# Attention block with modulation, one core: one product with ones per group, after VectorE has added the first pair of key tiles to key tile 2 between two DMAs

## The chip, the cores and the metric

One core of one Trainium2 chip runs the whole program. The metric is the device time of one launch in microseconds (us); three runs are given for the kernel before. The engines are TensorE (PE, with its weight loads listed as PEld), VectorE (DVE), ScalarE (ACT), GpSimd (POOL) and SyncE (SP), which here only issues DMAs. POOL issues DMAs of its own.

## The reference, cut to what matters

x is (16, 512, 512) in float32: 16 batches of 512 tokens. Each batch is normalised, modulated with a shift and a scale that come from `silu(cond) @ mod_w + mod_b`, projected to q, k and v for 16 heads of 32 columns, q and k are normalised and partly rotated, and attention, an output projection, a gate and the residual follow.

```python
h = _layernorm(x) * (scale + 1.0) + shift
qkv = (h @ w_qkv).reshape(B, T, 3, H, e).transpose(2, 0, 3, 1, 4)
q, k, v = qkv[0], qkv[1], qkv[2]
q = _apply_rope(_layernorm(q, q_norm_w), position)   # rotates columns 0 to 15 of 32
k = _apply_rope(_layernorm(k, k_norm_w), position)
scores = einsum('bhqe,bhke->bhqk', q, k) / sqrt(e)
attn = softmax(scores, axis=-1)
o = einsum('bhqk,bhke->bhqe', attn, v)
out = x + o.transpose(0, 2, 1, 3).reshape(B, T, D) @ w_out * gate
```

## The kernel before

The work is a pipeline written out by hand. There are 64 token tiles of 128 rows (`NT`) and 64 groups of four heads (`NS`, four groups to a batch). The main loop has one step for each group, s = 0 to 63. In step s the program computes scores and values for group s, the maxima of group s + 1, and, for tiles some steps away, the normalisation, the projections (v of tile s + 4, q and k of tile s + 6) and the output projection of tile s - 5. Each engine has its own list of instructions, in an order fixed by hand, and the engines meet at semaphores. Products in full precision are made of three passes of a high and a low part (`hT_hi` and `hT_lo`, `qk_hi` and `qk_lo`).

**Maxima.** `scores_by_query(g, t)` (L363) writes the scores of query tile t into the PSUM tensors SM and MB (two banks each), and `maxima(g, t)` (L954) reduces them on DVE, two reductions of 1024 columns. There are four such tiles for each group. `transpose_c` (L371) at the start of the next step waits for all of them.

**Scores and values.** `scores_by_key(s, t)` (L393, L397) writes the scores of key tile t with the maxima subtracted into SA and SM, `key_exponentials` (L716 for the SM half, L718 for the SA half) turns them into `probs`, and `weigh_values(s, t)` (L412) multiplies them with the values. `probs` has three buffers: key tile 0 uses buffer 0, key tiles 1 and 3 use buffer 1, key tile 2 uses buffer 2.

**The sums of the exponentials.** They are sums over all 512 keys, so over four tiles and over the 128 partitions of each. `add_keys(s, 1)` on POOL (L1174) issues a DMA that adds buffer 1 to buffer 0 (the first pair), and `add_keys(s, 3)` one that adds buffer 1 to buffer 2 (the second pair). `add_over_keys` (L421) then sums over partitions with a product with ones, once for each pair: the first pair at the end of step s, the second in step s + 1. ACT copies the first result out of MB (`move_first_sum`, L683), DVE adds the second (`add_sums`, L960), and ACT takes the logarithm and the exponential of its negative (L687, L691). Both results pass through a bank of MB, so `scores_by_query` of tile 3 waits for ACT's copy and that of tile 1 for DVE's addition.

**DVE around the turn of a step.** After `maxima(s + 1, 3)` come `normalize_x` (L921, L924), `x_statistics` and `aggregate_x` (L876, L882), `square_sums` (L888) and two `low_qk` (L943), for which `scores_by_query(s + 2, 0)` waits.

**POOL.** In each step: `add_keys(s, 1)`, `scale_o` (L1182), `add_residual` (L1168), two `rotate` of three instructions each (L1155, L1160, L1163), which wait for `normalize_qk` (L931), then `add_keys(s, 3)` and `output_low` (L1187).

Before the loop stand the modulation and the first six tiles, and after it the output projections of the last four tiles (`project_last`, L328) with their gates and residuals (L968, L1127).

## Time and profile before

| | |
|---|---|
| runs of the kernel before, median of 3 | 1816.01 us (1814.66 to 1819.80) |
| the profiled execution, its own time | 1818.37 us |
| its span | 1816.5 us |
| PE, busy share of the span | 93% |
| DVE, ACT, POOL | 69%, 56%, 40% |
| mean granted clock of TensorE | 0.975 |

The shares are means over the whole span: the start (before the loop), 58 steps with projections, and the end have different limits. Busy time of an engine that others do not wait for costs nothing, and a matmul's end is modelled. All times of rows are counted from the start of the span.

### The profile page before, as it was taken

The numbers are of one execution on the slowest core, as the hardware profiler recorded it, in microseconds if no ns is written. First come the engines' busy times: TensorE is split into PE (matmuls) and PEld (weight loads), VectorE is DVE, ScalarE is ACT, GpSimd is POOL, SyncE is SP. The second block draws the span as 40 slices with busy tenths as digits, with TensorE's granted clock in tenths as the row PEclk, the third lists the DMA queues.
The fourth block names the chain that finished last, engine by engine and source line by source line (L and its number), as shares of the span: only waits on it lengthen the run. The fifth ranks groups of instructions, "written<-read, shape, count | busy, mean of one in ns | idle before, by whom it ended". The sixth has DMA issues, their size and how long they took to land.

```text
span 1816.5 us, 32141 instructions
## 1 busy us (share of the span) xinstructions
PE 1691.9 (93%) x12326; PEld 987.8 (54%) x12326; DVE 1248.4 (69%) x1595; ACT 1024.5 (56%) x1544; POOL 721.3 (40%) x708
## 2 busy tenths in 40 slices
PE   5878899999999999999999999999999999998777
PEld 3544455555555555555555555555555555554334
DVE  8666666777777676767777776767777676765443
ACT  3335655655565566556555655665566556655442
POOL 2533244344334434443443444344434434443121
PEclk9879999999999999999999999999999999999888
DMA  6024354545545454655555464555545554544454
GB/s 216 13 47 99 83 133 105 126 107 128 117 105 135 111 132 96 134 117 107 126 119 126 99 137 108 112 121 125 125 102 131 113 115 111 128 99 96 108 116 116
DMA packets 55446, 206.43 MB, mean 114 GB/s; under 512 B 6640, under 2 KB 6640, under 8 KB 38912
## 3 DMA queue, kind: packets, MB, share of 16 engines
q0 software_dynamic: 18432, 134.23, 38.7%
q1 hardware_dynamic: 36864, 70.14, 11.3%
q8 instruction: 102, 1.67, 0.4%
q14 instruction: 48, 0.39, 0.1%
HBM read 53.25 MB, written 16.88 MB: 39 GB/s over the span
## 4 chain that ended last, share of the span: by engine, by line
PE 67%; DVE 21%; issue 6%; ACT 4%; DMA 2%; SPq 0%; POOL 0%; DVEq 0%; ACTq 0%; POOLq 0%
PE SA L393 10%; PE Y L320 10%; DVE cst L954 8%; PE Y L307 8%; PE MB L421 7%; PE O L412 7%; PE SM L363 6%; PE Y L310 6%; PE Y L314 6%; DVE qk_lo L943 4%; ACT probs L716 4%; DVE xin L921 3%; PE SA L397 3%; DVE bn L876 2%; PE SA L297 1%
## 5 line engine op out<-in xcount | busy, mean ns | idle before, releaser
L954 DVE TENSOR_REDUCE cst<-SM 128x2 fp32r<-128x1024 f32 x256 | 313.5, 1225 | 329.1 <-PE MB L363 329.1
L1174 POOL DMA_DIRECT2D probs<-probs x128 | 111.6, 872 | 777.6 <-ACT probs L718 748.8
L716 ACT ACTIVATE probs<-SM 128x1024 f32<-128x1024 f32 x256 | 262.0, 1023 | 260.4 <-PE SM L397 257.8
L954 DVE TENSOR_REDUCE cst<-MB 128x2 fp32r<-128x1024 f32 x256 | 311.4, 1216 | 0.0
L412 PE MATMUL O<-probs,vals 128*32 128x512 f32 x2048 | 277.1, 614 | 0.0
L718 ACT ACTIVATE probs<-SA 128x1024 f32<-128x1024 f32 x256 | 261.0, 1019 | 0.0
L623 ACT ACTIVATE rows<-Y 128x512 f32<-128x512 f32 x123 | 73.5, 598 | 281.5 <-PE Y L314 281.5
L307 PE MATMUL Y<-wqkv_hi,hT_hi 128*128 128x512 f32 x724 | 218.3, 424 | 2.8 <-ACT hT_hi L592 2.8
L310 PE MATMUL Y<-wqkv_hi,hT_lo 128*128 128x512 f32 x724 | 197.8, 396 | 6.2 <-DVE hT_lo L937 6.2
L363 PEld LDWEIGHTS SM<-qk_hi 32*128 32x128 f32 x512 | 50.0, 184 | 270.5 <-issue 80.0
L314 PE MATMUL Y<-wqkv_lo,hT_hi 128*128 128x512 f32 x724 | 195.9, 393 | 0.0
L1160 POOL TENSOR_TENSOR rows<-rows,rope_same 128x512 f32<-128x512 f32 x128 | 166.8, 1304 | 10.0
L363 PE MATMUL SM<-qk_hi 32*128 32x512 f32 x512 | 129.6, 498 | 44.0 <-DVE qk_lo L943 24.4
L310 PEld LDWEIGHTS Y<-wqkv_hi,hT_lo 128*128 128x128 f32 x724 | 137.2, 190 | 38.7 <-DVE hT_lo L937 7.1
L307 PEld LDWEIGHTS Y<-wqkv_hi,hT_hi 128*128 128x128 f32 x724 | 123.0, 190 | 63.1 <-issue 44.3
L393 PE MATMUL SA<-qk_hi 32*128 32x512 f32 x512 | 130.8, 506 | 25.3 <-DVE hT_lo L937 12.4
L1155 POOL TENSOR_TENSOR pair_part<-rows,rope_pair 128x256 f32<-128x256 f32 x128 | 95.6, 747 | 147.0 <-DVE rows L931 137.7
L314 PEld LDWEIGHTS Y<-wqkv_lo,hT_hi 128*128 128x128 f32 x724 | 137.3, 190 | 29.9
L960 DVE TENSOR_TENSOR sum_inv<-sum_inv,MB 128x512 f32<-128x512 f32 x63 | 43.3, 688 | 140.0 <-PE MB L421 140.0
L421 PE MATMUL MB<-probs,ones_r 128*32 128x512 f32 x1016 | 138.0, 616 | 0.2 <-DMA probs<-probs 0.2
L393 PE MATMUL SM<-qk_hi 32*128 32x512 f32 x512 | 131.6, 510 | 0.0
L363 PE MATMUL MB<-qk_hi 32*128 32x512 f32 x512 | 129.4, 502 | 0.0
(197 smaller groups left out, 3466.2 us busy)
## 6 DMA issues: line engine op xcount, KB each, us to landing
probs<-probs POOLq DMA_DIRECT2D x128, 1024.0 KB, 7.7
xin<-in_x_dram SPq DMA_DIRECT2D x62, 256.0 KB, 6.9
xres<-in_x_dram SPq DMA_DIRECT2D x60, 256.0 KB, 2.6
out_dram<-xres SPq DMA_DIRECT2D x60, 256.0 KB, 3.8
shift_scale<-mod_rows SPq DMA_DIRECT2D x15, 512.0 KB, 5.9
gate<-mod_rows SPq DMA_DIRECT2D x16, 256.0 KB, 5.3
probs<-in_L_cond_w_qkv_dram SPq DMA_DIRECT2D x2, 1024.0 KB, 11.3
rows<-in_L_cond_mod_w_dram SPq DMA_DIRECT2D x2, 1024.0 KB, 11.2
```

Source lines behind the costliest of these rows:

```text
L307: pe.matmul(bank, x_hi[:, k, :], wqkv_hi[:, k, cols], start=(k == 0), stop=False)
L310: pe.matmul(bank, x_lo[:, k, :], wqkv_hi[:, k, cols], start=False, stop=False)
L314: mm = pe.matmul(bank, x_hi[:, k, :], wqkv_lo[:, k, cols], start=False, stop=(k == DT - 1))
L320: mm = pe.matmul(bank, o[:, g, :], w[:, g, :], start=(m == 0), stop=(m == 11))
L363: mm = pe.matmul(qm_bank(i), qk_hi[r, g % 2, 0, cols], qk_hi[r, g % 2, 1, :], start=True, stop=True)
L393: pe.matmul(s_bank(i), a[r, ring, 1, cols], c[r, ring, 0, :], start=(a is qk_hi and c is qk_hi), stop=False)
L412: mm = pe.matmul(O[head_rows(i), :], vals[:, b % 2, t, E * h:E * (h + 1)], probs[:, probs_buffer(t), i, :], start=(t == 0), stop=(t == TT ...
L421: mm = pe.matmul(bank[head_rows(i), :], ones_r[:, 0:E].bitcast(F32), probs[:, t, i, :], start=True, stop=True, skip_group_check=True)
L716: act.activation(probs[:, a, 2:4, :], SM[:], ACT.Exp).then_inc(s_exp, 1)
L718: act.activation(probs[:, a, 0:2, :], SA[:], ACT.Exp).then_inc(s_exp, 1)
L954: dve.tensor_reduce(heads[:, 2 * half:2 * half + 2, 0], bank[:], AX.X, ALU.max, negate=True).then_inc(max_out, 1)
L1160: pool.tensor_tensor(r, r, rope_same[:, t, j, :].unsqueeze(1).to_broadcast([P, H, E]), ALU.mult).then_inc(rope_step, 1)
```

## The change

For each group there is one product with ones instead of two. After the first DMA, and after `weigh_values(s, 2)` has read buffer 2, DVE adds buffer 0 to buffer 2 (`add_pair`, 128 x 2048 elements, ahead of `maxima(s + 1, 3)`); the second DMA adds buffer 1 to buffer 2 after that, and `add_over_keys` reads buffer 2 once. ACT's logarithm reads the result straight from MB.

```diff
         ones_r = sb("ones_r", [P, P], F32R)
-        rope_same = sb("rope_same", [P, TT, 2, E])
+        rope_same = sb("rope_same", [P, TT, 2, R])
         rope_pair = sb("rope_pair", [P, TT, 2, R])
...
                 mm.then_inc(pv_step, 1)
 
-            def add_over_keys(g, t, bank):
-
-                pe.wait_ge(first_added if t == 0 else second_added, 16 * (g + 1))
+            def add_over_keys(g, bank):
+
+                pe.wait_ge(second_added, 16 * (g + 1))
                 for i in range(HG):
-                    mm = pe.matmul(bank[head_rows(i), :], ones_r[:, 0:E].bitcast(F32), probs[:, t, i, :],
+                    mm = pe.matmul(bank[head_rows(i), :], ones_r[:, 0:E].bitcast(F32), probs[:, 2, i, :],
                                    start=True, stop=True, skip_group_check=True)
                 mm.then_inc(ones_done, 1)
+
+            def add_last_sums(a):
+                for i in range(HG):
+                    mm = pe.matmul(MB[head_rows(i), 0, :], ones_r[:, 0:E].bitcast(F32), probs[:, a, i, :],
+                                   start=(a == 2), stop=(a == 1), skip_group_check=True)
+                if a == 1:
+                    mm.then_inc(ones_done, 1)
 
             pe.wait_ge(consts, 5)
...
+                    add_over_keys(s - 1, MB[:, 0, :])
                 weigh_values(s, 0)
...
                 scores_by_key(s, 3)
-                if group(s + 1):
-                    pe.wait_ge(max_out, 2 * TT * (s + 1) + 6)
-                add_over_keys(s, 0, MB[:, 0, :])
                 weigh_values(s, 2)
                 if group(s + 1):
                     scores_by_query(s + 1, 3)
                 if tile(s + 6):
                     pe.wait_ge(raw_out, raw_count(s + 6, 0))
                     project(s + 6, 1, Y[:])
-                if s == LAST:
-                    pe.wait_ge(first_summed, NS)
-                    project_last(1, 0, 2)
-                    pe.wait_ge(y_gated, s - 3)
-                    project_last(2, 0, 2)
+            pe.wait_ge(o_low, NT - 4)
+            pe.wait_ge(y_gated, NT - 5)
+            project_out(NT - 5, Y[:], 0, 12)
+
+            pe.wait_ge(pair_added, NS)
+            pe.wait_ge(sum_ln, LAST)
+            add_last_sums(2)
             pe.wait_ge(last_low, 3)
-            for t in range(3):
-                project_last(t, 2, 3)
+            project_last(0, 0, 3)
             weigh_values(LAST, 3)
-            add_over_keys(LAST, 2, SM[:, 0, :])
-            project_last(3, 0, 3)
+            add_last_sums(1)
+            for t in range(1, TT):
+                project_last(t, 0, 3)
             pe.wait_ge(last_low, NG)
             for t in range(TT):
...
+                act.activation(qk_hi[:, g % 2, j, :], MB[:, j, :], ACT.Copy, scale=pass_w[:, j:j + 1]
+                               ).then_inc(qk_high, 1)
 
...
-            def move_first_sum(g):
-                act.wait_ge(ones_done, 2 * g + 1)
+            def log_sums(g):
+                act.wait_ge(ones_done, g + 1)
                 if g > 0:
                     act.wait_ge(o_scaled, g)
                 else:
                     act.wait_ge(parts_out, 3)
-                act.activation(sum_inv[:], MB[:, 0, :], ACT.Copy).then_inc(first_summed, 1)
-
-            def log_sums(g):
-                act.wait_ge(sum_added, g + 1)
-                act.activation(sum_inv[:], sum_inv[:], ACT.Ln).then_inc(sum_ln, 1)
+                act.activation(sum_inv[:], MB[:, 0, :], ACT.Ln).then_inc(sum_ln, 1)
 
             def inverse_sums(g):
                 act.wait_ge(sum_ln, g + 1)
...
+                            act.wait_ge(pair_added, g)
                         else:
                             act.wait_ge(w_low[0], 1)
...
                 key_exponentials(s, 1, 0)
+                if s > 0:
+                    log_sums(s - 1)
                 key_exponentials(s, 1, 1)
                 if s > 0:
-                    log_sums(s - 1)
                     inverse_sums(s - 1)
...
-                if s == LAST:
+                if s - 4 >= 0:
                     output_high(s - 4)
...
             inverse_sums(LAST)
 
...
             def low_qk(g, j):
                 dve.wait_ge(qk_high, 2 * g + j + 1)
-                dve.tensor_tensor(qk_lo[:, g % 2, j, :], MB[:, j, :], qk_hi[:, g % 2, j, :].bitcast(F32),
-                                  ALU.subtract).then_inc(qk_low, 1)
+                dve.scalar_tensor_tensor(qk_lo[:, g % 2, j, :], MB[:, j, :], pass_w[:, j:j + 1],
+                                         qk_hi[:, g % 2, j, :].bitcast(F32), ALU.mult, ALU.subtract
+                                         ).then_inc(qk_low, 1)
...
-            def add_sums(g, bank):
-                dve.wait_ge(ones_done, 2 * g + 2)
-                dve.wait_ge(first_summed, g + 1)
-                dve.tensor_tensor(sum_inv[:], sum_inv[:], bank, ALU.add).then_inc(sum_added, 1)
+            def add_pair(g):
+                dve.wait_ge(first_added, 16 * (g + 1))
+                dve.wait_ge(pv_step, TT * g + 3)
+                dve.tensor_tensor(probs[:, 2], probs[:, 2], probs[:, 0], ALU.add).then_inc(pair_added, 1)
```

DVE's statistics of a tile move from before `low_qk` to after `maxima(s + 1, 0)`; the last tiles' additions are shared with POOL; the rotation multiplies only the 16 rotated columns, and the other columns' weights (`pass_w`) are applied when the q and k parts are made; `output_low` stands ahead of the second DMA.

```diff
             for s in range(LAST + 1):
-                if s > 0 and tile(s + 6):
-                    normalize_x(s + 6)
-                if s > 0 and tile(s + 7):
-                    x_statistics(s + 7)
-                    aggregate_x(s + 7)
-                if s > 0 and tile(s + 5):
+                if tile(s + 5):
                     square_sums(s + 5, 0)
                 if group(s + 1):
                     low_qk(s + 1, 0)
                     low_qk(s + 1, 1)
                     maxima(s + 1, 0)
+                if tile(s + 7):
+                    x_statistics(s + 7)
+                    aggregate_x(s + 7)
 
                 if tile(s + 5):
                     square_sums(s + 5, 1)
-                if s > 0:
-                    add_sums(s - 1, MB[:, 0, :])
                 if group(s + 1):
                     maxima(s + 1, 1)
                 if tile(s + 6):
...
+                add_pair(s)
                 if group(s + 1):
                     maxima(s + 1, 3)
+                if tile(s + 7):
+                    normalize_x(s + 7)
...
-            dve.wait_ge(ld_last, 16 * TT)
             for t in range(TT):
-                n = NT - TT + t
-                apply_gate(n, last_banks[t], last_gated[t])
-                dve.wait_ge(y_gated, n + 1)
-                dve.tensor_tensor(last_res[t], last_res[t], last_gated[t], ALU.add).then_inc(last_added, 1)
+                apply_gate(NT - TT + t, last_banks[t], last_gated[t])
+                if t % 2:
+                    dve.wait_ge(ld_last[t], 16)
+                    dve.wait_ge(y_gated, NT - TT + t + 1)
+                    dve.tensor_tensor(last_res[t], last_res[t], last_gated[t], ALU.add).then_inc(last_added[t], 1)
...
-                pool.tensor_tensor(r, r, rope_same[:, t, j, :].unsqueeze(1).to_broadcast([P, H, E]),
-                                   ALU.mult).then_inc(rope_step, 1)
+                pool.tensor_tensor(r[:, :, 0:R], r[:, :, 0:R], rope_same[:, t, j, :].unsqueeze(1)
+                                   .to_broadcast([P, H, R]), ALU.mult).then_inc(rope_step, 1)
...
             def add_keys(g, t):
                 pool.wait_ge(s_exp, 2 * (TT * g + t) + 2)
-                pool.wait_ge(pv_step, TT * g + t)
+                if t == 1:
+                    pool.wait_ge(pv_step, TT * g + t)
+                else:
+                    pool.wait_ge(pair_added, g + 1)
...
+                if s - 4 >= 0:
+                    output_low(s - 4)
                 if s < LAST:
                     add_keys(s, 3)
-                if s - 4 >= 0:
-                    output_low(s - 4)
-            add_keys(LAST, 3)
             add_residual(LAST - 4)
+            for t in (0, 2):
+                pool.wait_ge(ld_last[t], 16)
+                pool.wait_ge(y_gated, NT - TT + t + 1)
+                pool.tensor_tensor(last_res[t], last_res[t], last_gated[t], ALU.add).then_inc(last_added[t], 1)
 
```

In the start, the modulation weights are loaded first, the first tile's statistics are computed alone, and tiles 4 and 5 are projected earlier. At the end, the last group needs no second DMA (key tile 3 is summed by its own product, `add_last_sums`), and `project_last` goes behind the loop.

```diff
             load_modulation(1)
             load_modulation(0)
             sp.wait_ge(bias_set, 3)
-            for j in range(3):
-                sp.dma_start(bias_rows[j][0:E, :], mod_b[j * D:(j + 1) * D].rearrange("(a n) -> a n", a=1)
-                             .to_broadcast([E, D])).then_inc(ld_modb[j], 16)
-            for n in range(TT):
-                sp.dma_start(x_rows(n), x_t[0, n]).then_inc(ld_first[n], 16)
+            for j in (1, 0):
+                load_bias(j)
+            load_first(0)
+            load_weight(0)
+            for n in range(1, TT):
+                load_first(n)
             load_weight(2)
             load_weight(1)
             load_modulation(2)
+            load_bias(2)
+            for j, w in enumerate((q_norm_w, k_norm_w)):
+                sp.dma_start(pass_w[:, j:j + 1], bass.AP(tensor=w.tensor, offset=w.offset, ap=[[0, HG], [1, E], [1, 1]])
+                             ).then_inc(ld_pass, 16)
             sp.dma_start(wout_raw, w_out.rearrange("(c p) n -> p c n", p=P)).then_inc(ld_wout, 16)
 
             def load_x(n):
...
@@ -470,27 +494,24 @@
             project(1, 2, Y[:])
             pe.wait_ge(raw_out, raw_count(3, 0))
             project(2, 2, MB[:, 0, :])
+            transpose_x(4)
             pe.wait_ge(raw_out, raw_count(3, 1))
             project(3, 2, MB[:, 1, :])
             modulation_parts(2, O[:])
-            transpose_x(4)
             pe.wait_ge(v_out, 2)
             project(4, 0, Y[:])
+            transpose_x(5)
+            pe.wait_ge(v_out, 3)
+            project(4, 1, MB[:, 0, :])
             pe.wait_ge(parts_out, 3)
             pe.matmul(O[0:NB, :], sel, parts_sb[:, 2, :], start=True, stop=True).then_inc(mod_product, 1)
+            pe.wait_ge(v_out, 4)
+            project(5, 0, MB[:, 1, :])
             transpose_qk(0, 0)
             transpose_qk(0, 1)
-            pe.wait_ge(raw_out, raw_count(4, 0))
-            project(4, 1, Y[:])
-            scores_by_query(0, 0)
-            transpose_x(5)
-            pe.wait_ge(raw_out, raw_count(4, 1))
-            project(5, 0, Y[:])
-            scores_by_query(0, 1)
-            pe.wait_ge(raw_out, raw_count(5, 0))
             project(5, 1, Y[:])
-            scores_by_query(0, 2)
-            scores_by_query(0, 3)
```

## Rows read from the trace of the kernel before

**Rows 1.** The page: busy time of each engine

```profile
PE 1691.9 (93%) x12326; PEld 987.8 (54%) x12326; DVE 1248.4 (69%) x1595; ACT 1024.5 (56%) x1544; POOL 721.3 (40%) x708
```

**Rows 2.** One step: us, busy of PE, PEld, DVE, ACT, POOL; clock, DMA share, GB/s

```profile
1005.00:1031.30 26.30, 25.62 (x194) 15.03 (x193) 18.89 (x24) 15.72 (x25) 11.17 (x11) 1.00 0.49 108
```

**Rows 3.** Timeline, PE: start, length, line, what ended a wait

```profile
992.36 0.50 PE L393 MATMUL SA<-qk_hi 32*128 32x512 f32 x2
...
998.16 0.50 PE L393 MATMUL SA<-qk_hi 32*128 32x512 f32 x2
...
1001.15 0.50 PE L363 MATMUL SM<-qk_hi 32*128 32x512 f32 x2
...
1003.53 1.07 PE L314 MATMUL Y<-wqkv_lo,hT_hi 128*128 128x512 f32 x4
...
1004.44 0.46 PE L371 MATMUL SA<-ident_r,cst 128*128 128x128 f32 x4
...
1008.44 0.49 PE L363 MATMUL SM<-qk_hi 32*128 32x512 f32 x2 [0.46 <-DVE qk_lo L943]
...
1012.95 1.06 PE L421 MATMUL MB<-probs,ones_r 128*32 128x512 f32 x8
...
1018.67 0.49 PE L393 MATMUL SA<-qk_hi 32*128 32x512 f32 x2
...
1019.83 1.06 PE L412 MATMUL O<-probs,vals 128*32 128x512 f32 x8
...
1021.11 0.50 PE L363 MATMUL SM<-qk_hi 32*128 32x512 f32 x2 [0.22 <-ACT probs L716]
```

**Rows 4.** Timeline, DVE: the last reduction of a step's maxima

```profile
1002.85 1.22 DVE L954 TENSOR_REDUCE cst<-MB 128x2 fp32r<-128x1024 f32 x1
```

**Rows 5.** Chain that ended last, around 1005 us

```profile
1007.11 1.29 DVE qk_lo L943 x2
```

**Rows 6.** Timeline, POOL: the first two of the six instructions of the rotations

```profile
996.15 0.75 POOL L1155 TENSOR_TENSOR pair_part<-rows,rope_pair 128x256 f32<-128x256 f32 x1 [1.62 <-DVE rows L931]
...
996.98 1.29 POOL L1160 TENSOR_TENSOR rows<-rows,rope_same 128x512 f32<-128x512 f32 x1
```

**Rows 7.** Timeline, POOL and DVE, around 152 us

```profile
152.00 0.74 POOL L1155 TENSOR_TENSOR pair_part<-rows,rope_pair 128x256 f32<-128x256 f32 x1
152.83 3.21 POOL L1160 TENSOR_TENSOR rows<-rows,rope_same 128x512 f32<-128x512 f32 x1
...
152.34 2.55 DVE L1106 TENSOR_TENSOR wout_lo<-oT,wout_hi 128x2048 fp32r<-128x2048 f32 x1
```

**Rows 8.** Groups by line: count, busy us and mean ns, idle before

```profile
L943 DVE TENSOR_TENSOR qk_lo<-MB,qk_hi 128x512 fp32r<-128x512 f32 x128 | 82.4, 682 | 11.7 <-ACT qk_hi L657 11.7
...
L924 DVE SCALAR_TENSOR_TENSOR xin<-xin,rstd,shift_scale 128x512 f32<-128x512 f32 x60 | 46.2, 770 | 2.1
...
L1028 DVE TENSOR_TENSOR wqkv_lo<-probs,wqkv_hi 128x2048 fp32r<-128x2048 f32 x1 | 2.3, 2292 | 0.5 <-ACT wqkv_hi L586 0.5
```

**Rows 9.** The line L1174 (both DMAs of a group): all 128

```profile
DMA to landing us min/median/max: 6.9/7.7/9.6
```

**Rows 10.** PE alone, a stretch of 3 us: busy us, granted clock, DMA share, GB/s

```profile
173.00:176.00 3.00, 3.00 (x24) 0.50 1.06 226
```

**Rows 11.** Chain that ended last: first instruction of the loop, a transfer near the end

```profile
101.74 0.72 PE SA L371 x4
...
1794.05 7.48 DMA probs<-probs
```

**Rows 12.** Timeline, PE: instructions behind waits of over 1 us, outside the full steps

```profile
173.00 0.79 PE L393 MATMUL SA<-qk_hi 32*128 32x512 f32 x2 [2.57 <-DVE hT_lo L937]
...
176.56 0.50 PE L363 MATMUL SM<-qk_hi 32*128 32x512 f32 x2
...
1698.00 0.50 PE L393 MATMUL SA<-qk_hi 32*128 32x512 f32 x2 [1.42 <-DVE cst L954]
...
1708.76 0.79 PE L393 MATMUL SA<-qk_hi 32*128 32x512 f32 x2 [1.42 <-DVE cst L954]
```

More of the change, by code:

```diff
@@ L815, in _ @@
                     square(s + 6, 0)
-                if 0 <= s - 4 and s < LAST:
-                    output_high(s - 4)
             log_sums(LAST)
@@ new lines, in first_statistics, with first_inverse_roots @@
+            def first_statistics(m):
+                a, b = FIRST_TILES[m]
+                for n in range(a, b):
+                    dve.wait_ge(*((ld_first[n], 16) if n < TT else (ld_x[n % 2], 16)))
+                    dve.bn_stats(bn[:, n % TT, :], x_rows(n)).then_inc(first_stat[m], 1)
+                dve.wait_ge(first_stat[m], b - a)
+                for n in range(a, b):
+                    dve.bn_aggr(first_stats[:, n, :], bn[:, n % TT, :]).then_inc(first_stat[m], 1)
+            def first_inverse_roots(m):
+                a, b = FIRST_TILES[m]
+                half, work, root = half_var[:, a:b], newton[:, a:b], first_rstd[:, a:b]
+                dve.wait_ge(first_stat[m], 2 * (b - a))
+                dve.tensor_scalar(half, first_stats[:, a:b, 1], EPS, -0.5, ALU.add, ALU.mult
+                                  ).then_inc(first_step[m], 1)
+                dve.wait_ge(first_guess[m], 1)
+                dve.tensor_tensor(work, root, root, ALU.mult).then_inc(first_step[m], 1)
+                dve.wait_ge(first_step[m], 2)
+                dve.tensor_tensor(work, work, half, ALU.mult).then_inc(first_step[m], 1)
+                dve.wait_ge(first_step[m], 3)
+                dve.scalar_tensor_tensor(root, work, 1.5, root, ALU.add, ALU.mult).then_inc(first_step[m], 1)
@@ L894, in inverse_roots @@
                 done = NEWTON * (n - 2)
-                if n >= TT and tile(n):
-                    dve.wait_ge(x_stats, 2 * (n - TT) + 2)
+                if n >= FT and tile(n):
+                    dve.wait_ge(x_stats, 2 * (n - FT) + 2)
                 dve.wait_ge(ss_done, 2 * (n - 1))
```

180 lines of the change are left out of this document (84 added, 96 removed).

## The prediction

> **What bounds the kernel now.** I read four views in this order. The page first: PE is busy 93% of the span, DVE 69% [rows 1]. Then one step by itself: of 26.30 us PE is busy 25.62 at a granted clock of 1.00, which is the upper level of 2.4 GHz, DVE 18.89, POOL 11.17 [rows 2]. So in a full step PE has 0.68 us left, and everything taken off PE seems to pay. The timeline tells where that holds. From `scores_by_key(s, 3)` at 998.16 to `scores_by_query(s + 1, 3)` at 1001.15 there are 2.99 us, with the first product with ones between; the same pair for tile 2, without it, takes 1021.11 - 1018.67 = 2.44, and what ends the wait there is ACT's exponential [rows 3]. The next place is the turn of the step. PE ends its projection at 1003.53 + 1.07 = 1004.60, and DVE ends the maxima for which `transpose_c` waits at 1002.85 + 1.22 = 1004.07 [rows 3, 4]. So DVE is only half a microsecond ahead of PE here. Behind it DVE is late: `low_qk` ends at 1007.11 + 1.29 = 1008.40, PE waits 0.46 us for it, and it lies on the chain that ended last [rows 3, 5]. The reader is to see two chains that run side by side, PE's own and one through maxima, normalisation and `low_qk`. A full step takes 1018.67 - 992.36 = 26.31 us [rows 3], and there are 58 steps with projections.
>
> **Removed from PE.** One of the two products with ones, and with it the wait for ACT's copy. By the two distances above, `scores_by_query(s + 1, 3)` follows 0.55 us sooner, not the whole length of the product, because the exponential that frees SM holds it back as at tile 2.
>
> **Added to DVE.** `add_pair` is a `tensor_tensor` of 128 x 2048 in float32 with both inputs in SBUF. The one of that shape takes 2.29 us [rows 8]. It waits for `weigh_values(s, 2)`, which starts 1.16 us after `scores_by_key` and lasts 1.06 (as at 1018.67 and 1019.83, rows of tile 2 [rows 3]). From 998.16 that is 1000.38, and with 0.05 for the semaphore (PE follows `low_qk`'s end at 1008.40 by 0.04) DVE could start at 1000.43. Queued behind it is `maxima(s + 1, 3)`, and for that wait `transpose_c`, the transpositions of q and k, and so the whole next step. The two reductions cost 1.22 us each [rows 4], and DVE instructions in a row overlap by 0.08 (two `low_qk` of 0.68 take 1.29 [rows 5, 8]), so 2.36 for both. Without any hindrance they would end at 1000.43 + 2.29 - 0.08 + 2.36 = 1005.00, 0.93 us later than now.
>
> **What POOL does to it.** Two instructions that both need SBUF operands in this way don't run together. At 152 us POOL's L1155 runs until 152.74; a DVE addition of just this shape starts at 152.34 and ends at 154.89, which is 2.15 us after POOL's end; and POOL's next, begun at 152.83, takes 3.21 us where it takes 1.29 elsewhere, so it starts in earnest when DVE is done [rows 6, 7]. What is POOL at in the changed step at 1000.43? The two rotations begin at 996.15 and are six instructions. The changed kernel's are all of 256 columns, 0.74 to 0.75 us with gaps of 0.08 (one of 0.15 between the rotations). The sixth would run from 996.15 + 5 x 0.745 + 4 x 0.08 + 0.15 = 1000.35 to 1001.09. It starts 0.08 us ahead of the addition. So I take it that the addition is held until 1001.09 and ends at 1003.24, and the maxima end at 1003.24 - 0.08 + 2.36 = 1005.52: 1.45 us later than 1004.07. The bounds are these two, 0.93 and 1.45; I take the upper, by a margin of 0.08 us that a small shift turns round.
>
> **Given back behind the maxima.** From the end of the maxima to `scores_by_query(s + 2, 0)` it is now 1008.44 - 1004.07 = 4.37 us. The statistics and their aggregation leave this chain. `low_qk` becomes a `scalar_tensor_tensor`, 0.77 by the nearest row for 0.68, twice [rows 8]. Then DVE is no longer the later one: PE's own work from `transpose_c` at 1004.44 to 1008.44 is 4.00 us less its wait of 0.46 [rows 3], so 3.54 after the maxima plus 0.05. I take 3.55 (some of it was a short wait for ACT, now free), 0.82 less than 4.37. ACT's logarithm in place of DVE's addition lets `scores_by_query` of tile 1 go some 0.05 sooner. The bounds of what is given back are 0.78 and 0.95.
>
> **The full step** is 1.45 - 0.82 - 0.05 = 0.58 us longer. In the first five of the 58 steps nothing stands at POOL (no output projection yet, a longer wait elsewhere), so for those 0.93 - 0.87, about 0.05. 53 x 0.58 + 5 x 0.05 = 31 us. The five steps without projections have PE waiting for the maxima already, and no rotation: 0.93 - 0.05, 5 x 0.9 = 4.5 us.
>
> **At nothing.** POOL's shorter rotation (1.29 to 0.75 us, twice) lies behind what PE waits for; it costs something only where it meets DVE. `output_low` ahead of the second DMA: the output projection needs it a step later. The first DMA starts 0.6 us later, since ACT's logarithm stands ahead of the second exponential; it lands within 6.9 to 9.6 us, median 7.7 [rows 9], and between key tile 1's exponentials and tile 3's lie two of the step's four parts, some 13 of 26.3 us. The second DMA has less cover than it had. It is issued when the addition (1003.24) and the `output_low` held behind it (1.15 us more, as L1160 after 154.89 [rows 7]) are done, near 1004.6, 0.9 us ahead of the maxima's end. Its reader, the product with ones, comes 3.55 + (1012.95 - 1008.44) = 8.06 us after that end [rows 3]. 8.96 against a median of 7.7: covered, but not for the longest, 9.6. SP's loads and stores keep their order.
>
> The Trainium skill has a rule that speaks against this place of the DMA. SBUF — State Buffer, § SBUF: two separate sides, says that GpSimd can't write the descriptors of a DMA it issues while DVE holds the shared ports, and that the transfer then waits. Rows 7 show the ports held between instructions, and no row here shows it for a DMA. It makes the rival on the DMA below likelier and changes no term of the sum.
>
> **Start and end.** The loop begins at 101.74 us [rows 11]. The modulation weights no longer wait behind a load of 1 MB, but normalised tiles meet the same split of the weights on POOL, and tile 4's transposition now stands ahead of a projection. The gain is at most one such load (7.7 by the DMAs of 1 MB [rows 9]), the loss at most a projection's three passes of about 1 us [rows 3]; I take -2. At the end a DMA of 7.48 us leaves the chain [rows 11], while `project_last` work that lay inside the last step goes behind it; I take -7, between -10 and -3.
>
> **Sum.** 31 + 4.5 - 2 - 7 = +26 us on the profiled execution's own 1818.4, so 1844; the median of the runs lies 2.4 us under it: 1842. Rounded, **1840**.
>
> **The rivals.** (a) *The addition is not held by POOL* (not slower). If the sixth rotation instruction starts 0.1 us later, or the addition is ready 0.1 us sooner, DVE goes first. Then a full step changes by 0.93 - 0.87, about 0.05: 58 x 0.05 + 4.5 - 9 = -2, so 1814 against the median. For it: the margin is no more than the scatter of such rows. Against it: POOL goes on with `output_low` at once, so a POOL that is faster doesn't help; only a slower one does. It decides from an instruction of 0.77 us on, in place of 0.745. With the far ends of start and end, 1804 to 1822.
> (b) *The clock falls.* PE would wait from 1004.60 - 0.55 = 1004.05 to 1005.57, 1.5 us in every step, where now it hardly waits. Behind waits of 1.42 us the clock was once at its upper level (at 1698.00, matmuls of 0.50 us) and once at 1.2 GHz (at 1708.76, 0.79 us); behind one of 2.57 us the granted clock was 0.50 for 3 us [rows 10, 12]. There, `scores_by_key` to `scores_by_query` took 176.56 - 173.00 = 3.56 in place of 2.44, 1.1 us, and what follows loses some more, 1.4 in all. In half of 53 steps that is 37 us more: 1877. For it: the length of the wait. Against it: at 1708.76 a further wait stood just before, and in my step the 3 us before it are all work.
> (c) *The second DMA comes late.* If descriptors wait for the two `normalize_x` instructions, each of 0.77 us [rows 8], it lands up to 1.5 us later, 0.3 us too late on the median: with a scatter like that of rows 9 some 0.4 a step, 53 x 0.4 = 21 us: 1861.
>
> **How the numbers follow.** Forecast 45%, own range 1825 to 1855; (a) 25%; (b) 22%; (c) 8%. The range goes from 1806, which leaves out the lowest tenth or so of (a) with a better start, to 1882, beyond which lies a part of (b). About 0.3%, 5.4 us, is what a measurement of this kernel can tell from no change, so 1810.6 to 1821.5 is the middle. Of (a) 0.10 lies below it, 0.14 in it and 0.01 above; of the forecast 0.02 and 0.03, should start and end bring more than I took: faster 0.12, same 0.17, slower 0.71.
>
> **What would show it.** In the changed profile: a full step of 26.9 us; a wait of PE at `transpose_c` of about 1.5 us put down to the maxima; `add_pair` at 2.8 us where POOL's L1163 or its like stands, 2.3 in the early steps; hardly a wait for `low_qk` any more; `scores_by_key` to `scores_by_query` of tile 3 at 2.44; a granted clock of 1.00 in the full steps; no wait of PE at the product with ones; a loop that begins near 100 us. Wrong would be: `add_pair` at 2.3 throughout (then a), a granted clock under 1.00 in the full steps (b), waits on the DMA (c), or a start that moved by over 8 us.

## The result

The changed kernel takes 1863.0 us, median of four runs (1860.9 to 1865.4); the kernel before took 1815.3 beside it (1811.9 to 1819.8). The ratio is 1.0262, 95% interval 1.0234 to 1.0289: slower. The forecast was 1840, with a range from 1806 to 1882. The profiled execution took 1864.56, with a span of 1862.8.

### The profile page after: what moved, and what is told of

It is laid out like the page before. It is cut to its first block, busy times and chain, and to the rows that moved or that the text cites. A ratio compares the mean times of both kernels' runs of the same rounds, so it can differ in the third digit from the quotient of the medians.

```text
span 1862.8 us, 31019 instructions
## 1 busy us (share of the span) xinstructions
PE 1649.4 (89%) x11822; PEld 970.5 (52%) x11822; DVE 1354.9 (73%) x1604; ACT 1002.6 (54%) x1484; POOL 751.6 (40%) x709
## 4 chain that ended last, share of the span: by engine, by line
PE 69%; DVE 19%; ACT 7%; issue 4%; DMA 1%; SPq 0%; DVEq 0%; ACTq 0%; POOLq 0%
PE SA L410 12%; PE Y L339 9%; DVE cst L972 9%; PE Y L326 7%; PE O L429 7%; DVE probs L978 7%; ACT probs L732 7%; PE Y L329 6%; PE Y L333 6%; PE SM L380 5%; PE MB L438 3%; PE MB L361 3%; PE SA L414 3%; PE SA L388 2%; PE SA L316 1%
## 5 line engine op out<-in xcount | busy, mean ns | idle before, releaser
L972 DVE TENSOR_REDUCE cst<-SM 128x2 fp32r<-128x1024 f32 x256 | 312.6, 1221 | 266.1 <-PE MB L380 266.1
L1195 POOL DMA_DIRECT2D probs<-probs x127 | 109.5, 863 | 806.0 <-ACT probs L734 730.4
L972 DVE TENSOR_REDUCE cst<-MB 128x2 fp32r<-128x1024 f32 x256 | 310.7, 1214 | 0.0
L429 PE MATMUL O<-probs,vals 128*32 128x512 f32 x2048 | 281.5, 623 | 0.0
L978 DVE TENSOR_TENSOR probs<-probs 128x2048 f32<-128x2048 f32 x64 | 166.2, 2597 | 144.1 <-PE O L429 137.6
L380 PEld LDWEIGHTS SM<-qk_hi 32*128 32x128 f32 x512 | 53.5, 185 | 279.5 <-issue 152.1
L329 PE MATMUL Y<-wqkv_hi,hT_lo 128*128 128x512 f32 x716 | 193.6, 392 | 0.4 <-DVE hT_lo L954 0.4
L333 PE MATMUL Y<-wqkv_lo,hT_hi 128*128 128x512 f32 x716 | 191.3, 389 | 0.0
L1208 POOL TENSOR_TENSOR o_lo<-oT,o_hi 128x512 fp32r<-128x512 f32 x60 | 185.6, 3094 | 8.2 <-ACT o_hi L695 8.2
L380 PE MATMUL SM<-qk_hi 32*128 32x512 f32 x512 | 130.7, 496 | 51.3 <-ACT probs L732 41.9
L410 PE MATMUL SA<-qk_hi 32*128 32x512 f32 x512 | 130.0, 504 | 24.4 <-DVE cst L972 12.0
L333 PEld LDWEIGHTS Y<-wqkv_lo,hT_hi 128*128 128x128 f32 x716 | 134.6, 188 | 28.3
L410 PE MATMUL SM<-qk_hi 32*128 32x512 f32 x512 | 130.8, 507 | 0.0
L380 PE MATMUL MB<-qk_hi 32*128 32x512 f32 x512 | 130.5, 506 | 0.0
L388 PE MATMUL SA<-ident_r,cst 128*128 128x128 f32 x256 | 35.7, 266 | 104.0 <-DVE cst L972 104.0
```

The source lines that it names most:

```text
L329: pe.matmul(bank, x_lo[:, k, :], wqkv_hi[:, k, cols], start=False, stop=False)
L333: mm = pe.matmul(bank, x_hi[:, k, :], wqkv_lo[:, k, cols], start=False, stop=(k == DT - 1))
L380: mm = pe.matmul(qm_bank(i), qk_hi[r, g % 2, 0, cols], qk_hi[r, g % 2, 1, :], start=True, stop=True)
L410: pe.matmul(s_bank(i), a[r, ring, 1, cols], c[r, ring, 0, :], start=(a is qk_hi and c is qk_hi), stop=False)
L429: mm = pe.matmul(O[head_rows(i), :], vals[:, b % 2, t, E * h:E * (h + 1)], probs[:, probs_buffer(t), i, :], start=(t == 0), stop=(t == TT ...
L972: dve.tensor_reduce(heads[:, 2 * half:2 * half + 2, 0], bank[:], AX.X, ALU.max, negate=True).then_inc(max_out, 1)
```

## The profile after

The page's row of busy times, and the window of one full step, with its columns as in [rows 2]:

```profile
PE 1649.4 (89%) x11822; PEld 970.5 (52%) x11822; DVE 1354.9 (73%) x1604; ACT 1002.6 (54%) x1484; POOL 751.6 (40%) x709
```

```profile
1005.77:1032.91 27.14, 25.03 (x185) 14.82 (x185) 20.69 (x25) 15.48 (x23) 11.99 (x11) 1.00 0.57 126
```

PE has less to do, as intended, and the step is longer all the same: beside 25.03 us of work there are now 2.1 us of idle time, where [rows 2] had 0.68. The timeline of PE says where it sits (only the rows that the text uses; dots mark what is left out):

```profile
1005.77 0.54 PE L388 MATMUL SA<-ident_r,cst 128*128 128x128 f32 x4 [1.46 <-DVE cst L972]
...
1007.14 0.50 PE L410 MATMUL SA<-qk_hi 32*128 32x512 f32 x2
...
1009.58 0.50 PE L380 MATMUL SM<-qk_hi 32*128 32x512 f32 x2 [0.23 <-ACT probs L732]
...
1014.09 1.07 PE L438 MATMUL MB<-probs,ones_r 128*32 128x512 f32 x8
...
1025.59 0.49 PE L410 MATMUL SA<-qk_hi 32*128 32x512 f32 x2
...
1026.72 1.06 PE L429 MATMUL O<-probs,vals 128*32 128x512 f32 x8
...
1028.02 0.50 PE L380 MATMUL SM<-qk_hi 32*128 32x512 f32 x2 [0.23 <-ACT probs L732]
...
1032.91 0.54 PE L388 MATMUL SA<-ident_r,cst 128*128 128x128 f32 x4 [1.44 <-DVE cst L972]
```

L410 is `scores_by_key`, L429 `weigh_values`. `transpose_c` (L388) waits 1.46 and 1.44 us for the maxima; in [rows 3] it didn't wait. The scores by query (L380) no longer wait for `low_qk` but for ACT, and the product with ones (L438) waits for nothing. The two engines that make the wait, first DVE (the addition L978 and the last maxima L972), then POOL (the sixth rotation instruction L1181 and `output_low` L1208), by the timeline:

```profile
1027.92 2.66 DVE L978 TENSOR_TENSOR probs<-probs 128x2048 f32<-128x2048 f32 x1 [2.17 <-PE O L429]
1030.51 1.21 DVE L972 TENSOR_REDUCE cst<-SM 128x2 fp32r<-128x1024 f32 x1
1031.64 1.21 DVE L972 TENSOR_REDUCE cst<-MB 128x2 fp32r<-128x1024 f32 x1
```

```profile
1027.71 0.73 POOL L1181 TENSOR_TENSOR rows<-rows,pair_part 128x256 f32<-128x256 f32 x1
1028.40 3.33 POOL L1208 TENSOR_TENSOR o_lo<-oT,o_hi 128x512 fp32r<-128x512 f32 x1
```

DVE stood idle for 2.17 us until the product with key tile 2 (L429) ended, then added, and only then came the last maxima. The addition ends 1030.58 - 1028.44 = 2.14 us after POOL's last rotation instruction, and POOL's next takes 3.33 us.

So it is in 52 of the 53 full steps. In one, POOL and DVE are shown to start together, and DVE goes first: its addition takes 2.29 us, POOL's sixth rotation instruction 2.89, the wait of PE is 1.07 us, and the step is 1195.32 - 1168.56 = 26.76 us long. DVE, POOL, PE:

```profile
1190.70 2.29 DVE L978 TENSOR_TENSOR probs<-probs 128x2048 f32<-128x2048 f32 x1 [1.97 <-PE O L429]
```

```profile
1190.70 2.89 POOL L1181 TENSOR_TENSOR rows<-rows,pair_part 128x256 f32<-128x256 f32 x1
```

```profile
1195.32 0.54 PE L388 MATMUL SA<-ident_r,cst 128*128 128x128 f32 x4 [1.07 <-DVE cst L972]
```

The chain that ended last now goes through this place:

```profile
1000.77 2.68 DVE probs L978
1003.45 2.28 DVE cst L972 x2
```

Measured from one `transpose_c` to the next, the time went here (us; the first and last row run from the start and to the end of the span, and "forecast" is the prediction's figure for the difference):

| stretch | before | after | difference | forecast |
|---|---|---|---|---|
| start of the loop | 101.74 | 102.77 | +1.0 | -2 |
| first 5 steps | 138.90 | 143.42 | +4.5 | +0.25 |
| 53 full steps | 1396.88 | 1437.48 | +40.6 (26.36 to 27.12 each) | +31 |
| 5 steps after them | 129.23 | 133.09 | +3.9 | +4.5 |
| from the last `transpose_c` | 49.75 | 46.04 | -3.7 | -7 |

## The experiments

Times are medians, ratios are to the kernel before, run beside them (medians of 1810.9 to 1814.7 us), with their 95% interval. "Step" is the mean of the 53 full steps (26.36 before, 27.12 after).

**The same additions, one wait fewer.** In the changed kernel the exponential of the next group's key tile 0 always writes buffer 0, so the sum has to stand elsewhere, in key tile 2's buffer, and that can't be written before the product with key tile 2 has read it. Here the target is the other one, and the two buffers swap roles from group to group:

```diff
-        return 1 if t % 2 else t
+        return 1 if t % 2 else (t + 2 * (g % 2)) % 4
...
-                dve.wait_ge(pv_step, TT * g + 3)
-                dve.tensor_tensor(probs[:, 2], probs[:, 2], probs[:, 0], ALU.add).then_inc(pair_added, 1)
+                dve.wait_ge(s_exp, 2 * (TT * g + 2) + 2)
+                a = probs_buffer(g, 0)
+                dve.tensor_tensor(probs[:, a], probs[:, a], probs[:, 2 - a], ALU.add).then_inc(pair_added, 1)
```

> The changed kernel with one difference: the first pair is summed in the buffer of key tile 0, and VectorE adds key tile 2 to it there (it reads key tile 2's buffer instead of writing it); buffers 0 and 2 change places from group to group, so that the exponential of the next group's key tile 0 has a buffer that is free. The work of each engine is the same. The addition then doesn't wait for the product of the values with key tile 2, only for the exponentials of key tile 2 and the first DMA. My theory (the step is paid by where the addition stands, behind that product and ahead of the last maxima, not by its length): the addition starts at about 1025.8 instead of 1027.92, ends by 1028.5 before the last scores by query are there, the wait of 1.46 us before the transposition of the maxima goes, a full step takes 25.7 us instead of 27.12, and the kernel about 1780 us (1770 to 1795), faster than both kernels. Rival one (VectorE's 2.66 us more per step cost what they cost wherever they stand): 1855 to 1865. Rival two (VectorE and GpSimd get in each other's way in the new place and stretch the addition past the last scores): 1800 to 1830.

1765.97 us, ratio 0.9747 (0.9724 to 0.9769), step 25.59: 4 us below the expected range. This is 97 us less than the changed kernel and 47 less than the one before. PE, DVE and POOL by the timeline:

```profile
1005.81 0.46 PE L388 MATMUL SA<-ident_r,cst 128*128 128x128 f32 x4
```

```profile
1000.17 2.43 DVE L979 TENSOR_TENSOR probs<-probs 128x2048 f32<-128x2048 f32 x1
1003.07 1.23 DVE L972 TENSOR_REDUCE cst<-SM 128x2 fp32r<-128x1024 f32 x1 [0.47 <-PE MB L380]
```

```profile
999.71 0.74 POOL L1182 TENSOR_TENSOR rows<-rows,pair_part 128x256 f32<-128x256 f32 x1
1000.59 2.61 POOL L1174 TENSOR_TENSOR pair_part<-rows,rope_pair 128x256 f32<-128x256 f32 x1
```

The addition still meets POOL and stretches POOL's next instruction to 2.61 us, but it ends 0.47 us ahead of the scores for the last maxima, and PE doesn't wait at L388. Work of the same size costs next to nothing here.

**That wait put back.** The same kernel with one line more:

```diff
                 dve.wait_ge(s_exp, 2 * (TT * g + 2) + 2)
+                dve.wait_ge(pv_step, TT * g + 3)
```

> The kernel of the run alternate (pair summed in key tile 0's buffer, buffers 0 and 2 changing places) with one wait put back: VectorE's addition waits for the product of the values with key tile 2, which it no longer needs. If this wait is the price, as my theory has it, the addition starts again when that product ends, the wait before the transposition of the maxima is back at 1.0 to 1.5 us, the step at 27.0 to 27.2 us and the kernel at 1855 to 1868 us. If the gain of alternate came from something else (which buffers are read and written, the DMA's place), it stays near 1766.

1866.79 us, ratio 1.0307 (1.0290 to 1.0324), step 27.15.

```profile
1005.87 0.54 PE L388 MATMUL SA<-ident_r,cst 128*128 128x128 f32 x4 [1.46 <-DVE cst L972]
```

The whole loss is back with one wait, so the choice of buffers by itself had no part in the gain. The wait also puts off the second DMA, which is issued behind the addition; that this doesn't cost, the row of L438 above shows, where PE waits for nothing.

**No addition, and half of it.** In the first, DVE adds only in the last group, and the waits of others on the addition are replaced by those on the DMA and on the product; in the second, it adds two of the four heads. Both leave out part of the sums, so their outputs are not the attention's, and a small constant stands under the logarithm. The core of each edit:

```diff
-                add_pair(s)
+                if s == LAST:
+                    add_pair(s)
```

> The changed kernel without the pair addition in all groups but the last (the sums then hold key tiles 2 and 3 alone, and a small constant is added to them under the logarithm), all waits of the others on it replaced by the ones on the DMA and the product. It prices the addition as a whole. My theory: nothing of it but its delay of the last maxima costs, so the step is 25.5 to 25.7 us as in alternate, where the addition is made but hidden, and the kernel 1762 to 1772 us. If the addition also costs where it is hidden (VectorE busier, GpSimd held), this is faster than alternate by over 10 us.

```diff
-                dve.tensor_tensor(probs[:, 2], probs[:, 2], probs[:, 0], ALU.add).then_inc(pair_added, 1)
+                dve.tensor_tensor(probs[:, 2, 0:2], probs[:, 2, 0:2], probs[:, 0, 0:2], ALU.add).then_inc(pair_added, 1)
```

> The changed kernel with the pair addition over two of the four heads (1024 instead of 2048 columns; the small constant under the logarithm as in no_add). My theory (the addition stands on the path from the product with key tile 2 to the last maxima): it takes 1.15 to 1.3 us instead of 2.66, the wait of 1.46 us before the transposition falls by that to 0.0 to 0.2, and the step to 25.6 to 25.9 us: 1768 to 1790. If a fixed cost or GpSimd's hold make most of it, the wait falls by less than 1 us and the time stays above 1810.

Without it 1761.33 us, 0.9722 (0.9707 to 0.9736), step 25.55: within 5 us of the kernel that makes the addition and hides it, and 1 us below the expected range. The step of the two is the same within 0.05 us; the 5 us lie mostly outside the full steps. With half of it 1792.40 us, 0.9896 (0.9881 to 0.9911), step 26.09, by 2 us above the expected range, since the addition, held by POOL here too, took 1.61 us and not 1.3:

```profile
991.45 1.61 DVE L978 TENSOR_TENSOR probs<-probs 128x1024 f32<-128x1024 f32 x1 [2.17 <-PE O L429]
```

```profile
995.39 0.54 PE L388 MATMUL SA<-ident_r,cst 128*128 128x128 f32 x4 [0.41 <-DVE cst L972]
```

It is 1.05 us shorter than 2.66, and PE's wait falls by the same 1.05, from 1.46 to 0.41. So as long as PE waits there, the addition lies on the path with its whole length.

**Two products kept, the rest of the change too.** The sums are made as before in all groups but the last (the edit restores those functions and their waits, and it puts `output_low` behind the second DMA again; its core):

```diff
+                    add_over_keys(s, 0, MB[:, 0, :])
                 weigh_values(s, 2)
...
-                add_pair(s)
+                if s == LAST:
+                    add_pair(s)
```

> The changed kernel with the sums of the kernel before in all groups but the last: two products with ones per group, ScalarE's copy of the first, VectorE's addition of 512 columns, no pair addition, the second DMA not waiting for VectorE, and GpSimd's output_low behind it. The other parts stay: the shorter rotation, VectorE's order, the lead in and the tail. My theory: the pair addition is what costs, so this takes the time before or a little less: start +1, full steps as before (26.36) or up to 0.3 less, end -3.7, 1795 to 1816 us. Rival (the reordering of VectorE and ScalarE costs by itself): 1830 or more.

1794.06 us, 0.9911 (0.9887 to 0.9934), step 26.10: 1 us below the expected range. So the other parts of the change, but for the place of `output_low`, are worth 0.26 us a step, and the new sum with `output_low` ahead of the DMA costs 27.12 - 26.10 = 1.02. In its better place (alternate) the two together gain 26.10 - 25.59 = 0.51. How much of that is the sum's, this run doesn't say: the last experiment below has the sum in its better place and `output_low` behind the DMA as here, and its step is 26.21, so there the new sum gains nothing. The two products with `output_low` ahead of the DMA were not run.

**What stands at POOL.** Two edits: half of the rotation goes behind the second DMA, and the multiplication by the table has its old width (with the tables and copies of the kernel before).

```diff
                     rotate(s + 5, 0)
-                    rotate(s + 5, 1)
...
                     add_keys(s, 3)
+                if tile(s + 5):
+                    rotate(s + 5, 1)
```

> The changed kernel with GpSimd's second half of the rotation (three instructions of 0.73 us) moved behind the second DMA, so that GpSimd runs nothing with two streams while the pair addition starts. If the 0.37 us by which the addition is longer in full steps (2.66 instead of 2.29) come from GpSimd's instructions beside it, the addition takes 2.29 us, each full step loses up to 0.37 us, and the kernel takes 1843 to 1850 us. If the 2.66 us have another cause, the addition stays at 2.66 and the kernel at 1863. What could spoil it: the three instructions then meet the work ahead of the low parts of q and k and lengthen that by up to 0.7 us; then low_qk ends later than before and the time is 1863 or more.

```diff
-                pool.tensor_tensor(r[:, :, 0:R], r[:, :, 0:R], rope_same[:, t, j, :].unsqueeze(1)
-                                   .to_broadcast([P, H, R]), ALU.mult).then_inc(rope_step, 1)
+                pool.tensor_tensor(r, r, rope_same[:, t, j, :].unsqueeze(1).to_broadcast([P, H, E]),
+                                   ALU.mult).then_inc(rope_step, 1)
```

> The changed kernel with one part undone: GpSimd multiplies all 512 columns by the table again (1.3 us instead of 0.73, two times a step), the weights of the columns that aren't rotated are in the table, and the copies of q and k go without a scale. GpSimd's rotation then ends 1.1 us later, near 1029.5, over the pair addition. If that instruction of the two beside it sets its length, it grows by 0.3 to 0.6 us and the step with it: 1880 to 1895 us. If the pair addition is held for at most one instruction of GpSimd whatever its length is, it stays at 2.3 to 2.9 us and the time within 10 us of 1863. If the shorter rotation lay beside other work, 1863.

The first took 1874.50 us, 1.0354 (1.0329 to 1.0379), step 27.34. As a time this misses the 1843 to 1850 expected if POOL was the cause; it lies where the expectation had the spoiler. PE does wait for `low_qk` as feared there, 8 us in all in the full steps, but longer for something that the expectation didn't have (below). The rows settle the question of the addition. DVE, and PE at the turn of the step:

```profile
1028.28 2.29 DVE L978 TENSOR_TENSOR probs<-probs 128x2048 f32<-128x2048 f32 x1 [2.17 <-PE O L429]
...
1033.53 1.10 DVE L941 SCALAR_TENSOR_TENSOR xin<-xin,rstd,shift_scale 128x512 f32<-128x512 f32 x1
```

```profile
952.06 1.11 PE L361 MATMUL MB<-ident,rows 128*128 128x128 f32 x4 [1.38 <-POOL rows L1181]
...
1032.90 0.54 PE L388 MATMUL SA<-ident_r,cst 128*128 128x128 f32 x4 [1.07 <-DVE cst L972]
```

With POOL idle beside it, the addition takes 2.29 in every step, and three steps of four take 26.7 to 26.8 us, 0.37 less than the 27.12 after. In the fourth, PE begins a new batch and needs the rotated rows: it waits for POOL (1.38 here, 19.4 us in all in 14 waits), and these steps take 28.3 to 30.9. The second took 1889.51, 1.0429 (1.0410 to 1.0448), step 27.53:

```profile
988.44 2.94 DVE L974 TENSOR_TENSOR probs<-probs 128x2048 f32<-128x2048 f32 x1 [2.18 <-PE O L429]
```

```profile
987.96 1.27 POOL L1175 TENSOR_TENSOR rows<-rows,rope_same 128x512 f32<-128x512 f32 x1
```

POOL's longer instruction ends at 989.23, the addition at 991.38, 2.15 later. The addition is 0.28 us longer than 2.66, PE's wait at `transpose_c` grows from 1.46 to 1.72, and the median full step from 27.13 to 27.42. So the shorter rotation, which the forecast put at nothing unless it meets DVE, saves some 0.3 us in a step, because it is what DVE waits for. The mean of 27.53 has four steps of 28.6 to 28.7 in it, whose cause stays open.

**What is given back behind the maxima.** The statistics, put back ahead of `low_qk` in the changed kernel, and taken away from there in the kernel before, as the only edit. The first of the two edits:

```diff
+                if tile(s + 7):
+                    x_statistics(s + 7)
+                    aggregate_x(s + 7)
                 if tile(s + 5):
                     square_sums(s + 5, 0)
                 if group(s + 1):
                     low_qk(s + 1, 0)
                     low_qk(s + 1, 1)
                     maxima(s + 1, 0)
-                if tile(s + 7):
-                    x_statistics(s + 7)
-                    aggregate_x(s + 7)
```

> The changed kernel with one part undone: the statistics of the next tile of x (0.68 and 0.18 us) stand again ahead of the low parts of q and k instead of behind the first maxima. My theory says that putting them behind gave back only about half of what they take, since the scores by query after it then wait for ScalarE's exponentials (low parts end at 1009.07, the scores start at 1009.58): so undoing it costs 0.8 less 0.5, about 0.3 us per full step, 1863 + 18 = 1881 us (1874 to 1888). If all of it was given back (as my prediction had it) it costs 0.8 per step, 1905. If it lies beside other work, 1863.

> The kernel before with one part of the change alone: the statistics of the next tile of x (0.69 and 0.18 us) stand behind the first maxima instead of ahead of the low parts of q and k. My prediction took it that all of what leaves this chain, about 0.8 us, is given back (by its terms the step would fall from 26.36 to 25.6 and the kernel to about 1775 us, if only PE's wait of 0.46 us counts to 26.0 and 1795). My theory now: the scores by query after it also wait for ScalarE's exponential of key tile 0, never less than 2.44 us after the scores by key begin, and they stand at 2.66 (1005.78 to 1008.44), so only 0.22 us per full step comes back: 26.1 us and 1798 to 1806 us.

1885.05 us, 1.0406 (1.0383 to 1.0429), step 27.51, so +0.39; and 1802.24 us, 0.9921 (0.9905 to 0.9937), step 26.11, so -0.25. Both are in their expected ranges, and neither is the 0.8 that leaves the chain. PE and DVE in the second (L393 is `scores_by_key`, L363 `scores_by_query`):

```profile
998.18 0.50 PE L393 MATMUL SA<-qk_hi 32*128 32x512 f32 x2
...
1000.60 0.50 PE L363 MATMUL SM<-qk_hi 32*128 32x512 f32 x2 [0.21 <-ACT probs L716]
```

```profile
998.67 1.28 DVE L943 TENSOR_TENSOR qk_lo<-MB,qk_hi 128x512 fp32r<-128x512 f32 x2
```

From the scores by key to the scores by query there are 2.42 us, and what ends the wait is ACT's exponential. `low_qk` had ended at 998.67 + 1.28 = 999.95, 0.65 us earlier, for nothing.

**The second DMA ahead of `output_low`,** on the best kernel so far, in search of more:

```diff
-                if s - 4 >= 0:
-                    output_low(s - 4)
                 if s < LAST:
                     add_keys(s, 3)
+                if s - 4 >= 0:
+                    output_low(s - 4)
```

> The kernel of the run alternate with GpSimd's second DMA issued ahead of output_low, as in the kernel before. In alternate it is issued at 1006.02, behind output_low (1.29 us), and its reader comes 8.1 us later against a landing of 7.7 to 9 us, so it may be a little late in some steps. If that costs, this takes 2 to 10 us less than alternate (1756 to 1764 us); if the DMA is covered, the same within 3 us.

1799.00 us, 0.9900 (0.9881 to 0.9919), step 26.21: both expectations missed, the nearer by 30 us; it is 33 us slower than alternate. POOL, DVE and PE:

```profile
995.04 1.57 POOL L1209 TENSOR_TENSOR o_lo<-oT,o_hi 128x512 fp32r<-128x512 f32 x1
```

```profile
994.99 2.17 DVE L938 SCALAR_TENSOR_TENSOR xin<-xin,stats,shift_scale 128x512 f32<-128x512 f32 x1
...
998.46 1.40 DVE L960 SCALAR_TENSOR_TENSOR qk_lo<-MB,pass_w,qk_hi 128x512 fp32r<-128x512 f32 x2
```

```profile
999.92 0.51 PE L380 MATMUL SM<-qk_hi 32*128 32x512 f32 x2 [0.91 <-DVE qk_lo L960]
```

In alternate PE had waited for the DMA only seven times, 1.9 us in all, so little was to be won. But `output_low` now runs beside the first instruction of `normalize_x`, which takes 2.17 us instead of 0.73 (1.28 in the run alternate), `low_qk` is late, and PE waits 0.91 us for it. The order of POOL's queue, which the forecast put at nothing as well, is worth 0.6 us a step in this kernel; in the changed kernel, where PE waits for the maxima, it was not run.

## Why the prediction was right

**How far it was right.** The profiled execution is 46 us longer than the one before, where the sum had 26. The sign, the place and the cause were forecast; the size came out at little more than half. 1863 lies above 1825 to 1855, the forecast's own range. It is inside the full range only because that range was stretched to 1882 for rival (b), a falling clock, which had no part in it. That was luck. Of the missing 20 us, 10 lie in the full steps, 4 in the first five, 3 each in start and end.

**The mechanism was the one forecast.** A wait of about 1.5 us at `transpose_c` (1.46), put down to the maxima; the addition held by POOL's sixth rotation instruction in full steps (in 52 of 53) and 2.29 us long in the early ones (the line's least); hardly a wait for `low_qk`; 2.43 for tile 3 (1025.59 to 1028.02); no wait at the product with ones; a clock of 1.00: all are in the profile. Taking the wait for the product out and putting it back, and halving the addition, show it. That the hold by POOL would come was a margin of 0.08 us by the prediction's own words; the one full step in which DVE went first shows how near it was.

**+1.45 for the maxima measured 1.35.** From the scores by key of tile 3 to the end of the maxima it was 1004.07 - 998.16 = 5.91 us [rows 3, 4] and is 1032.85 - 1025.59 = 7.26. POOL held the addition for 0.52 us instead of 0.66.

**-0.82 given back was too much: the mis-sized term.** From the end of the maxima to the scores by query there are 1009.58 - 1005.72 = 3.86 us, not the 3.55 forecast, so 0.51 came back. The forecast took the maxima as the start and PE's own work as all that is left. But ACT's exponential of key tile 0 stands in between. That bound of 2.44 us was in [rows 3], used for tile 3 and overlooked for tile 0. There, in the kernel before, `scores_by_key` starts at 1005.78, and 1008.44 - 1005.78 = 2.66 was only 0.22 above it; after the change 1009.58 - 1007.14 = 2.44 is the bound itself. The row of before:

```profile
1005.78 0.50 PE L393 MATMUL SA<-qk_hi 32*128 32x512 f32 x2
```

So of PE's wait of 0.46 us, which the sum took as gone whole, 0.22 could go; the other 0.24 make most of the 0.31 too much. The 0.31 us in 53 steps are 16 us; with the 0.10 too much at the maxima and some 0.02 more between, this is the way from 0.58 to 0.77 a step.

**The five early steps** took 4.5 us more, not 0.25: the first two 2.4 together, the three after them 0.7 each. In the kernel before, one of the three has 2.44 us from the scores by key to the scores by query, so `low_qk` cost nothing there beyond the bound, and the 0.87 that the forecast set against the 0.93 was hardly there to be given back:

```profile
187.56 0.51 PE L393 MATMUL SA<-qk_hi 32*128 32x512 f32 x2
...
190.00 0.50 PE L363 MATMUL SM<-qk_hi 32*128 32x512 f32 x2 [0.22 <-DVE qk_lo L943]
```

Why the first two grew by more stays open.

**Start and end.** The start moved by +1.0 where -2 was forecast; the loop of the kernels with the same lead-in began between 101.8 and 103.6, so no gain is shown, and a loss hardly. The end was forecast 7 us shorter and is 3.7 shorter: 46.0 us against 49.75. Only in two_products, which has the same tail, is it 42.6, 7.1 less than before. In the changed kernel the last group's first DMA lands after 9.15 us, and ACT and DVE wait for it, as the chain has it:

```profile
1826.57 9.15 DMA probs<-probs
...
1841.28 4.21 PE MB L347 x9
```

Behind it PE waits 1.20 and 2.12 us and comes out at the lower clock (0.79 us for a first matmul that takes 0.50 otherwise; granted 0.50 from 1841.28 to 1845.49). In two_products this DMA landed after 7.0 us and the granted clock stayed 1.00. In all the other kernels with this tail it took 8.7 to 9.2 us, also in no_add, where no addition stands beside it but the last. So it isn't chance; what makes it longer stays open.

**The rivals.** (a) fell: the addition is held in all full steps but one. What it would have been worth, that one step and three of four steps of rotate_behind say: 0.37 us, so 26.75 a step, by which the kernel would be at some 1845 (an estimate: 53 x 0.37 = 20 less). Even then it would have been slower than before (a step of 26.36), not at 1814; the rival rested on the same 0.87 given back. (b) fell: behind 1.46 us of waiting the granted clock was 1.00 over the full steps, as the window over them has it in its third column from the end. (c) fell: both DMAs land as before (compare [rows 9]), and the product with ones doesn't wait. The window (columns as in [rows 2]) and the line L1195 (both DMAs of a group, all 127):

```profile
240.00:1680.00 1440.00, 1328.16 (x9775) 786.72 (x9769) 1096.30 (x1271) 823.02 (x1222) 633.14 (x584) 1.00 0.51 114
```

```profile
DMA to landing us min/median/max: 6.9/7.7/9.7
```

The rule of the Trainium skill beside (c) (SBUF — State Buffer, § SBUF: two separate sides), that a DMA of GpSimd is held up while DVE holds the shared ports, was not put to the test by the change: `normalize_x` starts at 1032.78, after POOL's 0.86 us of issuing from 1031.68 on have ended. In alternate it is put to the test. There the second DMA is issued from 1006.02 to 1006.86, beside the two instructions of `normalize_x` (1005.34 to 1006.62 and 1006.66 to 1007.41), and it lands after 6.9 us. For the 19 such issues between 400 and 900 us the landings are 6.9/7.3/8.7 (min/median/max). No delay shows. The page speaks of a 2-port perf-mode instruction of DVE, and no run here shows whether one of these is such.

## What to carry to other kernels

Before work is moved to an engine with idle time, read what ends that idle time: here DVE had 31% of the span free before the change, but the addition waited for a product on which only the choice of its buffer made it depend, and stood ahead of the one thing PE needed. Swapping the two buffers' roles took 97 us off for the same arithmetic. And when a late chain is shortened, look for the second one that ends at the same instruction; only the distance between the two is given back (0.25 us of 0.8 here). The best kernel of these runs with complete sums is the one with the alternating buffers, 1765.97 us; 0.6 us a step of that hangs on the order of two POOL entries, so queue order has to be priced as well as work.

## What the runs showed of the hardware

When POOL's `tensor_tensor` is under way as DVE's addition of 128 x 2048 becomes ready, the addition ends a fixed time after POOL's end, whichever of the rotation's instructions, of 0.73 to 1.28 us, POOL is running: 2.14 us after 1028.44, 2.15 after 989.23 and 2.15 after 1000.45, and 2.15 in [rows 7]. POOL's next instruction is held in turn (0.74 becomes 2.61, 1.29 becomes 3.33). Where the two are shown to start together (1190.70), DVE went first, and POOL's 0.73 became 2.89. This is as the Trainium skill has it (SBUF — State Buffer, § SBUF: two separate sides): whichever starts first keeps the shared ports for its whole instruction. What had not been expected is how much follows from it: moving one POOL instruction of 1.3 us behind the issue of a DMA cost 33 us (alternate_dma_first), and the kernel with two of them 0.55 us longer is 26 us slower (wide_rotation; some 15 of it, 53 x 0.29, by the addition), though POOL is busy only 40% of the time.
